# Audio attention: scores of a group issued ahead of the last group's transposes, with the ScalarE copies moved to match

**Profiler page.** One profiled execution on the slowest core, in us unless ns is written; L12 is line 12 of the kernel. 1 busy time (PEld: TensorE's weight loads), 2 busy tenths in 40 slices (PEclk: granted clock), 3 DMA queues, 4 the chain that ended last, 5 costly groups with the idle time before them and its releaser, 6 DMA issues.

```text
span 1257.8 us, 21131 instructions
## 1 busy us (share of the span) xinstructions
PE 1121.8 (89%) x6800; PEld 870.9 (69%) x6800; DVE 926.6 (74%) x2004; ACT 638.1 (51%) x1584; POOL 310.2 (25%) x406
## 2 busy tenths in 40 slices
PE   6988578877779856988999999999899999999988
PEld 3444246554544322567999999998799999999868
DVE  6479936577752799377888887888688878888962
ACT  4341043565533200436666666666566666666762
POOL 2420000000014110012434333443143443343600
PEclk9989889899989977899999999999999999999999
DMA  6660010300025800120101100101010110120001
GB/s 216 69 65 0 0 34 1 109 2 2 1 76 65 139 6 0 34 76 21 31 26 33 33 21 25 30 24 35 13 31 27 33 29 18 32 63 9 5 1 34
DMA packets 36702, 46.22 MB, mean 37 GB/s; under 512 B 7458, under 2 KB 29476, under 8 KB 36004
## 3 DMA queue, kind: packets, MB, share of 16 engines
q1 hardware_dynamic: 36644, 45.46, 15.8%
HBM read 33.92 MB, written 1.05 MB: 28 GB/s over the span
## 4 chain that ended last, share of the span: by engine, by line
PE 53%; DVE 7%; issue 2%; ACT 2%; POOL 1%; SPq 0%; DMA 0%; ACTq 0%
PE bank L770 15%; PE bank L772 15%; PE bank L771 15%; PE bank L837 4%; DVE AR L1366 3%; PE bank L508 2%; PE bank L812 1%; DVE AR L1384 1%; PE bank L622 1%; PE bank L293 0%; DVE PB L1606 0%; SPq L418 0%; POOL P L1792 0%; DVE XNT L269 0%; DVE NM L1589 0%
## 5 line engine op out<-in xcount | busy, mean ns | idle before, releaser
L1792 POOL TENSOR_TENSOR P<-P,RI 128x257 f32<-128x257 f32 x256 | 151.9, 616 | 318.1 <-DVE RI L1600 318.1
L1173 ACT ACTIVATE P<-bank,NM 128x257 f32<-128x257 f32 x256 | 119.5, 473 | 86.5 <-DVE NM L1589 85.0
L622 PE MATMUL bank<-AR,CONST 128*128 128x512 f32 x144 | 83.9, 742 | 48.6 <-DVE AR L1384 48.6
L1737 POOL TENSOR_TENSOR AR<-AR 128x512 f32<-128x512 f32 x8 | 8.2, 1041 | 378.5 <-ACT AR L979 378.5
L1589 DVE TENSOR_REDUCE NM<-bank 128x1 f32<-128x257 f32 x256 | 97.1, 417 | 5.5 <-PE bank L772 3.2
L622 PEld LDWEIGHTS bank<-AR,CONST 128*128 128x128 f32 x144 | 33.4, 240 | 97.4 <-DVE AR L1384 58.1
L497 PE MATMUL bank<-AR,WRK 128*128 128x512 f32 x208 | 95.7, 615 | 3.0 <-ACT AR L1011 2.8
L1594 DVE TENSOR_TENSOR PT3l<-bank,PT3h 128x512 fp32r<-128x512 f32 x128 | 86.0, 672 | 10.8 <-ACT PT3h L1163 10.8
L1163 ACT CAST PT3h<-bank 128x512 fp32r<-128x512 f32 x128 | 76.1, 594 | 32.8 <-PE bank L837 32.7
L1582 DVE TENSOR_TENSOR X<-bank,X 128x512 f32<-128x512 f32 x128 | 86.7, 677 | 1.8 <-PE bank L812 1.8
L1179 ACT CAST C3h<-bank 128x256 fp32r<-128x256 f32 x128 | 48.2, 376 | 74.4 <-PE bank L772 68.7
(11 more groups left out here) (202 smaller groups left out, 3395.8 us busy)
## 6 DMA issues: line engine op xcount, KB each, us to landing
AR<-AR SPq DMA_DIRECT2D x80, 128.0 KB, 6.4
WQK<-in_w SPq DMA_DIRECT2D x32, 256.0 KB, 2.6
KV<-in_w SPq DMA_DIRECT2D x2, 2048.0 KB, 7.8
WV<-in_wv SPq DMA_DIRECT2D x16, 256.0 KB, 2.6
WO<-in_w SPq DMA_DIRECT2D x32, 128.0 KB, 2.0
WRK<-in_wrk SPq DMA_DIRECT2D x1, 3200.0 KB, 12.2
WRK<-in_wrk SPq DMA_DIRECT2D x1, 2304.0 KB, 12.8
X<-in_x SPq DMA_DIRECT2D x2, 512.0 KB, 4.3
```

The costliest lines, as they stand in the source:

```text
L622: last = nc.tensor.matmul(banks[q][:, :], IDENT, src[:, 2 * q:2 * q + 2, :], start=(n == 0), stop=(n == 8), skip_group_check=True)
L1173: nc.scalar.activation(P3[:, s % 2, tt, 0:T + 1], banks[tt][:, 0:T + 1], ACT.Exp, bias=NM3[:, s % 2, tt:tt + 1], accum_out=RS3[:, s % 2, t ...
L1792: nc.gpsimd.tensor_tensor(P3[:, s % 2, tt, 0:T + 1], P3[:, s % 2, tt, 0:T + 1], RI3[:, s % 2, tt:tt + 1].to_broadcast([P, T + 1]), ALU.mul ...
```

**Old kernel.**

- time, median of 3: 1260.4 us
- profiled execution, its own time: 1259.74 us
- its span: 1257.8 us
- PE busy (TensorE matmul): 1121.8 us (89%)
- DVE busy (VectorE): 926.6 us (74%)
- ACT busy (ScalarE): 638.1 us (51%)
- mean granted TensorE clock: 0.958

**Computes.**

```python
Q = (hidden_states @ Wq.T).reshape(B, Tt, HEADS, HEAD_DIM).transpose(0, 2, 1, 3)   # 16 heads of 16
K = (a @ Wk.T).reshape(B, Ta, HEADS, HEAD_DIM).transpose(0, 2, 1, 3)               # a = layer norm of audio_kv
V = (a @ Wv.T).reshape(B, Ta, HEADS, HEAD_DIM).transpose(0, 2, 1, 3)
scores = jnp.einsum('bhtd,bhsd->bhts', Q, K) * scale
scores = jnp.where(mask, scores, jnp.float32(-jnp.inf))
attn = jax.nn.softmax(scores, axis=-1)
out = jnp.einsum('bhts,bhsd->bhtd', attn, V)
return hidden_states + jnp.tanh(gate) * (out.transpose(0, 2, 1, 3).reshape(B, Tt, D) @ Wo.T)
```

**Patch.** In TensorE's order, an iteration's scores go ahead of the transpose of head 0 of the last group. In ScalarE's order, the copy of head 0 goes ahead of the exponents of head 0; the copy of head 2 is written ahead of the exponents of head 3, which is the place it had (behind those of head 2). VectorE's order is as it was.

```diff
                 for it in range(N + 3):
+                    if it < N:
+                        group_scores(it)
                     if 1 <= it <= N:
                         if it == 1:
                             pe.wait_ge(q1_out, 4)
                         unit_turn(it - 1, 0)
-                    if it < N:
-                        group_scores(it)
-                    if 1 <= it <= N:
                         unit_turn(it - 1, 1)
                     if 2 <= it < N + 2:
                         group_values(it - 2)
...
                     for g in range(4):
+                        if it and g == 0:
+                            take_turned(it - 1, 0)
+                        if it and g == 3:
+                            take_turned(it - 1, 2)
                         if it < N:
                             weights(it, g)
-                        if it and g in (0, 2):
-                            take_turned(it - 1, g)
```

**After the run.** Run time went down by 0.97%.

The changed kernel takes 1247.83 us (median of 4 executions, 1246.88 to 1249.67) against 1260.31 us before (4 executions, 1260.05 to 1260.7): a ratio of 0.9903, 95% interval 0.9885 to 0.992, 12.5 us less.

The account below looks back on a forecast made before the run. VectorE and TensorE take turns in the audio attention, TensorE becoming the limit in plain groups; savings of 3.9, 6.6 and 1.2 make 11.7 us, taken as 10 for a lower clock, giving 1250.4 us, range 1243 to 1257.

Parts of the forecast that it names:

- the delay was order and not dependency: Audio attention: scores, placed first, could start some 1.1 us earlier, about 0.1 us after VectorE's last row minimum.
- Which part of the delay weighed most: Audio attention: the transpose ahead of the scores waited 0.77 us for a ScalarE copy, then took 0.63 us.
- Plain groups, 5.95 to 5.3 us: Audio groups without division, added batch or projection: TensorE becomes the limit, 0.65 us saved each, six groups 3.9 us.
- Groups with a division or an added batch, 1.1 us saved: Audio groups where VectorE stays the limit: its wait falls from 1.9 to about 0.8 us, six groups 6.6 us.
- Groups with the output projection, 0.4 us: Audio groups with the 1.89 us output projection ahead of the scores: about 0.4 us saved each, three groups 1.2 us.
- The sum, 11.7 us: Audio stage: savings of 3.9, 6.6 and 1.2 us in plain, division or sum, and projection groups, together 11.7 us.
- some lost in the first groups at a low clock: First audio groups, which ran at a lower granted clock: some saving is lost, so 10 us is taken, not 11.7.
- The feared loss, ScalarE's copy holding the exponents and through them the transposes: Audio attention: ScalarE's earlier copy costs 15 groups some 0.6 us each, ending near 1269 us; slower was given 0.06.

**Why the prediction was right.**

The main cause of the 12.5 us is that TensorE's scores of a group no longer stand in its order behind a transpose that waited for a late copy by ScalarE. With the scores moved alone, and ScalarE left as it was, the kernel took 1247.41 us, against 1247.83 with the whole change and 1260.3 to 1260.8 before; with ScalarE's half alone it took 1259.22. The stage from its first to its last scores went from 107.40 to 94.34 us.

**That the delay was order and not dependency: right.** The forecast read from the timeline that VectorE's last row minimum ended 1.2 us before the next scores began, though the minima are all that the scores need. After the change, where VectorE sets the pace, the scores begin 0.15 us after the last minimum (258.48 to 258.63), where 0.1 was forecast. Putting one more transpose ahead of the scores made the kernel slower, 1273.65 us, so the same lever works both ways. The Trainium skill, "TensorE: Matmul & The Clock Gate", section "The mechanism", says that matmuls start and end in program order, "strict FIFO, no reordering". The traces agree: in the kernel before, the scores began at 299.34, 0.56 us after the transpose ahead of them had begun at 298.78, though the last of the row minima that they wait for was taken at 298.15.

**Which part of the delay weighed most: named, not weighed.** The forecast named both the transpose's 0.77 us wait for the copy and its own 0.63 us. Removing mainly the wait, by moving another ScalarE copy (that of head 2) ahead of one pair of exponents with TensorE's order untouched, cut the transposes' waits for ScalarE copies from 11.6 to 2.6 us, shortened the stage by 9.2 of the 13.06 us (7.5 of 11.9 counted by groups at a like clock) and brought the kernel to 1249.65. So most of the delay could have been cured on either engine. Only the plain groups (5.51 against 4.99 us) and those with the output projection (8.38 against 7.95) gain more by TensorE's reorder.

**Plain groups, 5.95 to 5.3 us: the mechanism right, the term too small.** The forecast added scores, one transpose and the values, 3.52 us, and three more transposes. The groups took 4.99, so 0.95 was saved and not 0.65. TensorE is the limit there, as forecast: one such group has it busy in all of its time. The row (windows view: start and end, length, busy time and instructions of TensorE's matmuls, its weight loads, VectorE, ScalarE and GpSimd, granted clock) of the kernel after:

```profile
241.57:246.61 5.04, 5.04 (x65) 3.43 (x65) 3.99 (x18) 4.46 (x11) 0.00 (x0) 1.00 0.02 5
```

But the forecast charged 0.6 us for each further transpose, the duration of one that stands alone. In pairs, two of them take 1.03 us from the start of the first to whatever follows (247.68 to 248.71), 0.52 each.

**Groups with a division or an added batch, 1.1 us saved: about right for one group, but one group too many.** Before and after at the full clock or within 2% of it: 7.97 and 7.03 us with a division (0.94 saved), 7.58 and 7.69 against 6.60 with an added batch (0.98 and 1.09). As forecast, VectorE sets the pace there: its wait for scores behind a division fell from 1.80 us (at 263.88, before) to 0.86 (at 259.94, after), where 0.8 was forecast. But the forecast counted six such groups, 6.6 us; there are five, three with a division and two with an added batch. Its 15 groups take in the first, which took 4.33 us both before and after.

**Groups with the output projection, 0.4 us: right.** 8.39 became 7.95, 0.44.

**The sum, 11.7 us, less some lost in the first groups at a low clock: right in part by luck, and the discount was the wrong way.** The groups at the full clock give 6 x 0.95 + 3 x 0.94 + 3 x 0.44 + 0.98 + 1.09, 11.9 us. That this meets the 11.7 is partly luck: the plain groups gave 5.7 us where 3.9 was forecast, and those with a division or an added batch 4.9 where 6.6 was, so two errors cancel. The stage lost 13.06. The rest, 1.15 us, is the clock giving time back: the mean granted clock over the stage was 0.94 before and 0.96 after. Of the plain groups, two near the start, which ran at a low clock before (one of them after it too), saved 1.05 and 1.68 us and not 0.95; two groups with a division, at a low clock before, saved 1.89 and 1.88; one plain group, at a low clock only after, lost 0.62. Stretches at less than the full clock are these in the kernel before:

```profile
231.26:241.93 10.67, 7.00 (x53) 4.92 (x52) 6.98 (x34) 8.16 (x19) 0.00 (x0) 0.75 0.29 125
241.93:248.65 6.72, 5.87 (x66) 3.86 (x65) 4.13 (x18) 4.24 (x10) 0.00 (x0) 0.89 0.02 4
...
284.47:293.39 8.92, 6.84 (x65) 4.12 (x65) 6.13 (x20) 4.43 (x11) 0.00 (x0) 0.82 0.01 2
...
315.41:324.32 8.91, 6.77 (x65) 4.12 (x64) 6.13 (x20) 4.36 (x10) 0.00 (x0) 0.83 0.00 0
```

and these in the kernel after:

```profile
231.95:241.57 9.62, 5.98 (x49) 4.51 (x49) 6.52 (x34) 6.96 (x17) 0.00 (x0) 0.82 0.31 133
...
285.20:291.77 6.57, 6.57 (x64) 4.57 (x64) 3.98 (x18) 4.35 (x11) 0.00 (x0) 0.74 0.01 2
```

The forecast of 1250.4 us was thus 2.6 us too high mainly because of the clock: 1.7 us were taken off for it, and it gave 1.15 back. The transposes charged singly and the group counted too many all but cancel.

**The feared loss, ScalarE's copy holding the exponents and through them the transposes: did not come.** ScalarE's copies do now wait 17.9 us for transposes in the stage, a wait that was 3.9 us before, but it costs nothing: with the scores moved and ScalarE's order left alone, the time is the same, and the weight loads of the transposes wait as long for exponents (16.4 us, against 16.6 with the copy moved too). ScalarE is busy 65 of the stage's 94 us. The copy's move brought no gain either, so half of the change could have been left out.

**What to carry to other kernels.**

When an engine idles for another's result, look at what stood ahead of that result in the producer's queue, and follow that instruction's own wait: here VectorE's wait was booked on TensorE's scores, while moving one ScalarE copy ahead of a pair of exponents took 9.2 us off the stage, of the 13.06 that the whole change took. Two cures exist, reordering the producer or hastening what blocks it, and where a third dependency binds anyway they are worth the same; work that a pipeline doesn't need next belongs behind work that another engine is waiting for. Cost the new limit from the back-to-back spacing of its instructions, not from the duration of one that stands alone.

**What the runs showed of the hardware.**

The granted clock differed between orders of the same work. TensorE's 16 score matmuls take 1.15 us at the full level (granted clock 1.00, 2.4 GHz) and 2.09 us at the lower one (granted clock 0.50 from 285.20 to 287.20 us in the kernel after, 1.2 GHz). In the kernel after, one plain group ran partly at the lower level and took 6.57 us instead of 4.99; ahead of it TensorE had waited 1.03 us for a VectorE copy and 0.74 us for row minima:

```profile
283.83 0.63 PE L701 MATMUL bank<-CONST,P 128*128 128x128 f32 x4 [1.03 <-DVE PT L1505]
285.20 2.09 PE L687 MATMUL bank<-AR,Q 32*128 32x256 f32 x16 [0.74 <-DVE NM L1496]
287.22 1.74 PE L701 MATMUL bank<-CONST,P 128*128 128x128 f32 x8
...
291.77 1.15 PE L687 MATMUL bank<-AR,Q 32*128 32x256 f32 x16
```

With the scores behind two transposes five of the 16 groups of scores took 1.77 us or more, against three before and one after the change, and the mean granted clock of the stage was 0.90, against 0.94 and 0.96. That order cost 6 us by the groups at a like clock, and its stage was 11.2 us longer. Whether the waits brought the clock down wasn't tried apart. Such waits alone don't tell when it falls: in the kernel after, the same two waits (1.04 us at 257.26 and 0.74 at 258.63) stand ahead of scores that took 1.15 us, at the full level.
